# Expert groups in sweeps over all experts, with all weights resident and rows combined batch by batch

### What is the reference?

```python
x = x + 0.5 * ffn(layernorm(x))     # stage 0
x = x + attn(layernorm(x))          # conv, gates, recurrence over 512 tokens
x = x + 0.5 * ffn(layernorm(x))     # stage 1

def ffn(x):                          # T = 4096 tokens
    probs = softmax(x @ Wr.T)        # E = 8 experts
    scores, experts = top_k(probs, 2); scores /= scores.sum(-1)
    cap = 1280                       # 1.25 * T * 2 / E
    y_fb = gelu(x @ fw1 + fb1) @ fw2 + fb2
    for e in range(8):
        elig = (experts == e).any(-1) & ~fallback
        pos = cumsum(elig) - 1       # place in the expert, in token order
        # the first cap tokens: y[tok] += w * (gelu(x[tok] @ W1[e] + b1[e]) @ W2[e] + b2[e])
        # the others: y[tok] = y_fb[tok], and no later expert takes them
```

### Which lines change?

Groups now run in sweeps: sweep n holds the n-th group of each of the eight experts. The weights of all experts are loaded once at the start and stay in SBUF (split once, in stage 0); to make room the buffers of the expert stage share memory with those of the recurrence. There are 16 buffers for gathered rows instead of 5, and the gathers read their indices straight from `slot_tok`. For each batch VectorE computes how many sweeps it needs (`need`), and GpSimd waits for that many before it fetches the batch's rows, lower and upper together; the first two batches are fetched between the fallback's gathers and its Fori, and in stage 0 VectorE joins them inside the expert loop, after groups 36 and 38. `y_rows` is one tensor for both stages and is filled with zeros over all its 102 tiles, where before only the fallback's 22 tiles of two tensors were.

```diff
-PAIRS = E // 2
-GPP = 2 * GPE
+NG = GPE * E
+SWEEPS = GPE + 1
+EARLY = (NG - 4, NG - 2)
-XG = GPE
-NHI = 4
+XG = 16
+NACT = 3
...
+        def group(n):
+            sweep, e = divmod(n, E)
+            return e, e * TPE + sweep * GT
...
         def _(sp):
-            for s in range(2):
-                sp.dma_start(w_sb[s][:], w_ffn[s, :, :]).then_inc(w_in[s], 16)
-            sp.dma_start(r_sb[:], rows.partition_broadcast(P)).then_inc(recur_in, 16)
+            for e in range(E):
+                sp.dma_start(w_raw[e], w_ffn[e, :, 0:I]).then_inc(w_in[e], 16)
+                sp.dma_start(w_two[e][:], w_ffn[e, :, I:]).then_inc(w_in[e], 16)
+                if e == 1:
+                    sp.dma_start(r_sb[:], rows.partition_broadcast(P)).then_inc(recur_in, 16)
...
+                def swept(n):
+                    for s in range(2):
+                        sp.wait_ge(q.y_stored[s], y_filled(m) + 16 * n * E // 2)
+                    sp.sem_inc(sweeps, 1)
+
+                for n in range(NG):
+                    e, tile = group(n)
+                    sp.wait_ge(q.y_ready, n + 1)
+                    sp.dma_start(slots_of(y_rows, tile * P, GS), y_sb[n % 2]).then_inc(q.y_stored[n % 2], 16)
+                    if n > E and n % E == 1:
+                        swept(n // E)
+                swept(GPE)
...
-            half = FB_SLOTS // 2
-            for m in range(2):
-                for s in range(2):
-                    sp.dma_start(slots_of(y_rows[m], FB_TILE0 * P + s * half, half),
+            half = NST * P // 2
+            for s in range(2):
+                sp.dma_start(slots_of(y_rows, s * half, half),
...
         def _(po):
+                for n in range(NG):
+                    e, tile = group(n)
+                    if n >= XG:
+                        po.wait_ge(q.turned, n - XG + 1)
+                    for t in range(GT):
+                        po.indirect_dma_start(
+                            out=xg[n % XG][:, t, :], out_offset=None, in_=xn_rows[m],
+                            in_offset=bass.IndirectOffsetOnAxis(ap=slot_tok[:, tile + t:tile + t + 1], axis=0),
+                        ).then_inc(gathered[n % XG], 16)
...
+            def wait_rows(m, b):
+                n = po.value_load(need[0:1, b:b + 1], min_val=1, max_val=SWEEPS)
+                po.wait_ge(sweeps, n + m * SWEEPS)
+                hold()
...
+            def rows_for_out(b):
+                wait_rows(1, b)
+                for k in range(TOP_K):
+                    if b >= 2:
+                        po.wait_ge(yg_in[b % 2][k], landed_by(1, b - 2))
+                    for t in range(TB):
+                        fetch_row(1, b, k, t, back_rows[b * TOP_K + k], yg_in[b % 2][k])
...
+            for m, rows_of_batch in enumerate((rows_for_norm, rows_for_out)):
+                gather_slots(m, lambda: first_rows(m, rows_of_batch))
+                for b in range(2, B):
+                    rows_of_batch(b)
...
         # VectorE
+                for n in range(NG):
+                    if m == 0 and n + 2 < E:
+                        split_w(n + 2)
+                    if n + 2 < NG:
+                        take_x(n + 2)
+                    take_y(n)
+                    if m == 0 and n in EARLY:
+                        take(EARLY.index(n))
...
             moe_stage(0)
-            take(0)
             scale_x(0)
-            take(1)
...
             moe_stage(1)
-            dv.wait_ge(lo_in, 16 * NT)
             for b in range(B):
-                add_rows(lo_rows[b], 0, b).then_inc(lo_joined, 1)
-            dv.wait_ge(lo_joined, B)
-            with dv.Fori(0, B // NHI) as n:
-                for u in range(NHI):
-                    dv.wait_ge(hi_in[u], n * (16 * TB) + 16 * TB)
-                    add_rows(hi_rows[u], 1, n * NHI + u).then_inc(hi_joined, 1)
+                for k in range(TOP_K):
+                    dv.wait_ge(yg_in[b % 2][k], landed_by(1, b))
+                    if k:
+                        dv.wait_ge(join_step, B + b + 1)
+                    add_rows(back_rows[b * TOP_K + k], k, b).then_inc(joined if k else join_step, 1)
```

More of the change, by code:

```diff
@@ L55 @@
 N_PREP = 3 * 2 + 4 + 9
-assert TPE % GT == 0 and FB_SLOTS % GS == 0 and GPP % 2 == 0
+assert TPE % GT == 0 and FB_SLOTS % GS == 0 and E % 2 == 0
 C_B1 = 0
@@ L85, in macaron @@
         xn_rows = [nc.dram_tensor(f"xn_rows{m}", [T, D], F32).ap() for m in range(2)]
-        y_rows = [nc.dram_tensor(f"y_rows{m}", [NST * P, D], F32).ap() for m in range(2)]
+        y_rows = nc.dram_tensor("y_rows", [NST * P, D], F32).ap()
         ident = sb("ident", [P, P])
@@ L109, in macaron @@
         gate_w = sb("gate_w", [P, 3, NC_, P])
-        w_sb = [sb(f"w_sb{s}", [P, 2 * I]) for s in range(2)]
-        w_hi = [sb(f"w_hi{s}", [P, I], F32R) for s in range(2)]
-        w_lo = [sb(f"w_lo{s}", [P, I], F32R) for s in range(2)]
+        w_hi = [sb(f"w_hi{e}", [P, I], F32R) for e in range(E)]
+        w_lo = [sb(f"w_lo{e}", [P, I], F32R) for e in range(E)]
+        w_two = [sb(f"w_two{e}", [P, I]) for e in range(E)]
         w_fb = sb("w_fb", [P, 2 * I])
@@ L162, in macaron @@
         xgT_fb = sb("xgT_fb", [P, GS])
-        hT = [sb(f"hT{s}", [P, NI, GS]) for s in range(2)]
-        y_sb = [sb(f"y_sb{s}", [P, GT, D]) for s in range(2)]
+        y_rot = sb("y_rot", [P, 2, GT, D])
         idx_fb = [sb(f"idx_fb{s}", [P, GT], I32) for s in range(2)]
-        xg_fb = [sb(f"xg_fb{s}", [P, GT, D]) for s in range(2)]
-        back_hi = [sb(f"back_hi{u}", [P, TB], I32) for u in range(NHI)]
-        back_now = [sb(f"back_now{s}", [P, 2, TB], I32) for s in range(2)]
         yg = [sb(f"yg{s}", [P, 2, TB, D]) for s in range(2)]
-        act = [sb(f"act{s}", [P, NC_, S]) for s in range(2)]
+        act = [sb(f"act{s}", [P, NC_, S]) for s in range(NACT)]
         zs = [sb(f"zs{s}", [P, NC_, S]) for s in range(2)]
@@ L189, in macaron, with halves, rows_of @@
         y_err = sb("y_err", [P, NT])
-        mix = [sb(f"mix{c}", [P, S]) for c in range(NC_)]
         scan = [sb(f"scan{c}", [P, S]) for c in range(NC_)]
-        h_out = [sb(f"h_out{s}", [P, NC_, S]) for s in range(2)]
-        lo_rows = [v[:, h, :].rearrange("p (t d) -> p t d", d=D) for v in (*act, *zs) for h in range(NC_)]
-        hi_rows = [yg[s][:, k, :, :] for s in range(2) for k in range(TOP_K)]
+        def halves(v):
+            return [v[:, c, :] for c in range(NC_)]
+        def rows_of(v, n):
+            return v.rearrange("p (t d) -> p t d", d=D)[:, 0:n, :]
+        w_raw = [*halves(sig_i[0]), *halves(sig_i[1]), *halves(sig_h), *(v[:] for v in scan)]
+        xg = [rows_of(v[:, k, :].rearrange("p (h n) -> p h n", h=2)[:, h, :], GT)
+              for v in (total, seed, ninp, drive) for k in range(NC_) for h in range(2)]
+        hT = [v[:].rearrange("p c (k n) -> p (c k) n", n=GS) for v in (fgt, cand)]
+        y_sb = [y_rot[:, s, :, :] for s in range(2)]
+        xg_fb = [rows_of(act[2][:, 0, s * GS:(s + 1) * GS], GT) for s in range(2)]
+        xgT_fb = act[2][:, 1, 0:GS]
+        hot_b = [act[0][:, u, :].bitcast(F16).rearrange("p (j n) -> p j n", n=P) for u in range(2)]
+        hot_a, hot_t = ([v[:, u, 0:HOT * NST // 2].bitcast(F16).rearrange("p (j n) -> p j n", n=NST) for u in range(2)]
+                        for v in zs)
+        back_rows = [rows_of(h, TB) for v in (act[0], act[1], zs[0], zs[1], sig_f, sig_h, *sig_i) for h in halves(v)]
         bank = [ctx.enter_context(nc.psum_tensor(f"bank{b}", [P, 512], F32)) for b in range(8)]
@@ L221, in macaron @@
         wfb_in = sem("wfb_in")
-        w_in = [sem(f"w_in{s}") for s in range(2)]
+        w_in = [sem(f"w_in{e}") for e in range(E)]
+        w_split = sem("w_split")
+        gathered = [sem(f"gathered{u}") for u in range(XG)]
+        sweeps = sem("sweeps")
         made = sem("made")
@@ L227, in macaron @@
         xn_stored = [sem(f"xn_stored{u}") for u in range(NXN)]
[L228 to L232, removed]
         out_done = sem("out_done")
@@ L283, in macaron @@
             sem(n) for n in ("shifted", "expd", "match_ready", "match_counted", "over_known"))
[L284 to L288, removed]
+        fb_ready, fb_counted, fb_known, back_ready = (
+            sem(n) for n in ("fb_ready", "fb_counted", "fb_known", "back_ready"))
+        inv_done, idx_ready = (sem(n) for n in ("inv_done", "idx_ready"))
         yg_in = [[sem(f"yg_in{s}_{k}") for k in range(TOP_K)] for s in range(2)]
@@ L293, in macaron @@
         a_norm = NormSems(lambda name: sem(f"a_{name}"))
+        a_ln_var = sem("a_ln_var")
         a_xnT_ps = sem("a_xnT_ps")
@@ L322, in slots_of, with y_filled, landed_by, gathered_by @@
             return rows_ap[bass.ds(first, n), :].rearrange("(t p) d -> p t d", p=P)
[L324 to L330, removed]
+        def group(n):
+            sweep, e = divmod(n, E)
+            return e, e * TPE + sweep * GT
+        def y_filled(m):
+            return 0 if m else 16
+        def landed_by(m, b):
```

(185 more changed lines are left out.)

111 lines of the change are left out of this document (37 added, 74 removed).

### What does the profiler show before the change?

One profiled execution on the slowest core, in us unless ns is written; L12 is line 12 of the kernel. 1 busy time (PEld: TensorE's weight loads), 2 busy tenths in 40 slices (PEclk: granted clock), 3 DMA queues, 4 the chain that ended last, 5 costly groups with the idle time before them and its releaser, 6 DMA issues.

```text
span 699.5 us, 11063 instructions
## 1 busy us (share of the span) xinstructions
PE 486.3 (70%) x3256; PEld 408.1 (58%) x3256; DVE 369.3 (53%) x998; ACT 318.4 (46%) x689; POOL 309.0 (44%) x365
## 2 busy tenths in 40 slices
PE   1903599999994599999994661138999999960000
PEld 1902499999994244444452660128999999950000
DVE  5279344443332449999998835773444443312411
ACT  4706344444442388888875640253444444410000
POOL 4300676655525755541000000027765556577864
PEclk9999999999998699999998555557999999996555
DMA  8630144444333111110000210003543534322232
GB/s 270 205 113 0 36 108 124 112 109 108 109 88 100 53 34 31 34 30 16 0 1 0 62 60 0 0 8 68 116 111 111 99 112 111 79 77 57 60 90 79
DMA packets 57237, 52.15 MB, mean 75 GB/s; under 512 B 6960, under 2 KB 50096, under 8 KB 57072
## 3 DMA queue, kind: packets, MB, share of 16 engines
q1 hardware_dynamic: 47856, 32.55, 15.4%
q0 software_dynamic: 9344, 19.16, 12.9%
HBM read 31.76 MB, written 19.92 MB: 74 GB/s over the span
## 4 chain that ended last, share of the span: by engine, by line
PE 48%; DVE 25%; POOL 10%; issue 10%; DMA 3%; ACT 2%; DVEq 1%; POOLq 0%; SPq 0%; ACTq 0%
PE bank L1171 19%; PE bank L1162 5%; PE bank L1161 5%; PE bank L1163 5%; POOL yg L571 4%; PE bank L1099 3%; PE bank L1148 3%; DVE x_res L974 2%; PE bank L1224 2%; POOL act L558 2%; POOL zs L558 2%; DVE scan L1031 2%; DVE hot_a L891 2%; PE bank L1243 2%; DVE stats L754 2%
## 5 line engine op out<-in xcount | busy, mean ns | idle before, releaser
L649 ACT ACTIVATE hT<-bank,b_now 128x256 f32<-128x256 f32 x320 | 125.7, 475 | 160.1 <-PE bank L1163 160.0
L501 POOL DMA_INDIRECT xg<-xn_rows,idx_now x160 | 155.4, 971 | 89.7 <-PE bank L1148 48.3
L1171 PE MATMUL bank<-w_sb,hT 128*128 128x128 f32 x1280 | 155.3, 275 | 0.0
L1171 PEld LDWEIGHTS bank<-w_sb,hT 128*128 128x128 f32 x1280 | 149.3, 191 | 0.0
L940 DVE TENSOR_TENSOR y_sb<-bank,r_sb 128x256 f32<-128x256 f32 x80 | 34.0, 425 | 160.5 <-PE bank L1171 160.5
L1161 PE MATMUL bank<-x_hi,w_hi 128*128 128x256 f32 x320 | 97.9, 306 | 0.0
L1162 PE MATMUL bank<-x_lo,w_hi 128*128 128x256 f32 x320 | 90.9, 284 | 0.0
L1163 PE MATMUL bank<-x_hi,w_lo 128*128 128x256 f32 x320 | 90.8, 284 | 0.0
L528 POOL DMA_INDIRECT yg<-y_rows,back x64 | 63.6, 994 | 59.1 <-DVE x_res L974 25.8
L495 POOL COPY idx_now<-slot_tok 128x10 int32 (+1 forms) x16 | 3.4, 213 | 191.8 <-DVE slot_tok L895 191.7
L1162 PEld LDWEIGHTS bank<-x_lo,w_hi 128*128 128x128 f32 x320 | 62.0, 194 | 0.0
(11 more groups left out here) (195 smaller groups left out, 742.2 us busy)
## 6 DMA issues: line engine op xcount, KB each, us to landing
y_rows<-y_sb SPq DMA_DIRECT2D x82, 128.0 KB, 1.9
w_sb<-w_ffn SPq DMA_DIRECT2D x16, 512.0 KB
xn_rows<-xn SPq DMA_DIRECT2D x16, 256.0 KB, 2.3
y_rows<-zeros SPq DMA_DIRECT2D x4, 704.0 KB, 7.6
xg<-xn_rows,idx_now POOLq DMA_INDIRECT x160, 2.9
x_res<-x SPq DMA_DIRECT2D x4, 512.0 KB, 7.3
out<-x_res SPq DMA_DIRECT2D x8, 256.0 KB, 2.4
r_sb<-rows SPq DMA_DIRECT2D x1, 1152.0 KB, 9.1
```

Of the source, the lines that this page charges most:

```text
L501: po.indirect_dma_start(out=xg[u][:, t, :], out_offset=None, in_=xn_rows[m], in_offset=bass.IndirectOffsetOnAxis(ap=idx_now[s][:, u * GT + ...
L649: ac.activation(hT[s][:, c, :], ps_h[s][c], ACT.Gelu, bias=b1_now[e][:, c:c + 1]).then_inc(q.gelu_done, 1)
L1171: ins = pe.matmul(ps_y[s][:, t, :], hT[s][:, c, t * P:(t + 1) * P], w_sb[e][:, I + c * D:I + (c + 1) * D], start=(c == 0), stop=(c == NI - 1))
```

### How long did it take before?

| what | before |
|---|---|
| time, median of 3 | 702.4 us |
| the profiled execution: its own time / its span | 701.25 us / 699.5 us |
| TensorE busy, of the span | 486.3 us (70%) |
| VectorE busy | 369.3 us (53%) |
| ScalarE busy | 318.4 us (46%) |
| GpSimd busy | 309.0 us (44%) |
| row gathers `xg<-xn_rows`, x160, mean | 971 ns |
| additions to `x_res`, x96, mean | 345 ns |
| bytes moved by DMA | 52.15 MB |

### What did the forecast say?

TensorE's expert stretches were to keep their length and GpSimd's row fetches, one every 1.25 us, to set the end; 702.4 + 11 - 6 - 1 - 23 = 683 us, range 671 to 696.

### Did it help?

The edit saved 5.5% of the run time.

| | before | after |
|---|---|---|
| time, median (of 4 runs each) | 701.96 us | 663.32 us |
| lowest to highest | 701.24 to 703.01 us | 662.16 to 663.84 us |
| ratio, 95% interval | 1 | 0.9446 (0.9427 to 0.9465) |
| span of the profiled execution | 699.5 us | 661.2 us |
| TensorE / VectorE / ScalarE / GpSimd busy | 486.3 / 369.3 / 318.4 / 309.0 us | 484.7 / 362.0 / 316.8 / 295.4 us |

What follows compares the result with a forecast made beforehand.

Steps and rivals of the forecast that it cites:

- the stretches ahead of it: Everything before the last stage: +11 us at the start, -6 us before the recurrence, -1 us for stage 0's staging copy.
- The end, forecast at -23 us: Stage 1's tail, set by GpSimd's fetches every 1.25 us: last issue at 669 us instead of 692, -23 us.
- Eight register loads: In GpSimd's tail after the fallback's gathers: eight register loads add 8 us to the 64 row fetches, reaching 664 us.
- One blocked fetch: In the tail: 6 us allowed because one fetch took 6.79 us instead of 0.94 while VectorE added back to back.
- rival of 706 us: VectorE's 64 additions (17 us) block GpSimd, join gains nothing, zero fill costs 5 us: 706 us; chance of slower 0.06.
- The fallback's gathers: In stage 1: the 80 gathers end near 567 us, and the fallback's gathers take GpSimd to 576 us.
- The plain count: At the end: GpSimd issues one fetch every 1.25 us, so 64 row fetches take 80 us.
- The start, forecast at +11 us: Before stage 0: 3.1 MB more weights ahead of the first store of normalised rows, at 283 GB/s, cost 11 us.
- The gap ahead of the recurrence: After stage 0: joining batches 0 and 1 inside the expert loop saves about 9 of 18 us, stalls cost 3: -6 us.
- The zero fill: At the start: the larger zero fill (6.7 MB) ends before the first gathers and costs 0.
- The staging copy's loss of 1 us: Ahead of each stage's gathers the staging copy of indices goes, forecast as -1 us in stage 0.

### Why was the prediction wrong?

Forecast was 683 us in a range of 671 to 696; measured were 663.3 us. The direction and the main mechanism, an end set by how early GpSimd can issue its row transfers, held. The range did not: the last stage's gain was forecast at 23 us and measured at 36.6, and the stretches ahead of it were forecast to cost 4 us and gained 1.7.

**The main cause.** The kernel's end is set by GpSimd's issues of row transfers, 1.25 us each. Before, its first fetch of output rows came at 601.5 us, held back first by five gather buffers that tied it to TensorE, and then by the order expert by expert, in which rows are complete only when seven experts are stored. After, it comes at 572.8 us, in the midst of the matmuls, and from there GpSimd never waits. With fetches held in the changed kernel until all sweeps were stored, they started 42.0 us later, the span grew by 41.5 us and the kernel took 704.5 us: no gain left. With the gathers held to five groups ahead they started 21.4 us later, the span grew by 21.1 us and the kernel took 684.1 us. In the kernel before, gathers run ten groups ahead gave 698.6 us against 702.3 us, as GpSimd then stood idle for 21.3 us. So the early start, 28.7 us of the 38.3 between the two spans, needs both parts. Another 11.4 us come from the 64 fetches following each other faster, and 1.8 are given back after the last one.

**The end, forecast at -23 us, measured at -36.6.** This is the step that failed. The forecast let the gathers, the fallback's gathers and 64 fetches follow one another at 1.25 us each, and added time to that. It put the last issue at 669 us; it was at 651.9, and what it had beyond the plain count of issues was all too large:
- Eight register loads, taken as 8 us, a cost that no row of the kernel before had shown: nothing is seen of them. The pause between the last fetch of one batch and the first of the next is 0.30 us, as between any two.
- One blocked fetch, taken as 6 us: none was blocked. In the kernel before one took 6.79 us while VectorE made 32 additions without a break. In the changed kernel VectorE waits for its own additions after the first four and then after every eighth, and the longest fetch in that stretch took 1.01 us. Additions in runs of 20 and 24, put into the changed kernel, brought two fetches of 3.90 and 3.63 us and cost 4.2 us. So the block was real, and the forecast missed that the change itself had removed its cause. Its rival of 706 us, in which VectorE's 64 additions block GpSimd nearly throughout, failed by the same rows.
- The fallback's gathers made way for the first fetch at 572.8, not 576: 3 us, of which 2.5 are the gathers themselves (6.5 us where 9 were taken).

These are the 17 us between 669 and 651.9. Of them 1.7 came from ahead of the stage, and 1.8 were given back after the last issue (9.3 us to the end instead of 7.5, cause open), which leaves the 14 between -23 and -36.6.

The plain count, 64 fetches at 1.25 us, was right: 79.1 us from first to last, where before they took 90.6 with the blocked fetch (5.9 us more than a plain one) and eight staging copies of indices (0.72 us each, 5.8 us together).

The Trainium skill, "SBUF — State Buffer", section "SBUF: two separate sides", says that VectorE and GpSimd share a pair of ports as an exclusive lock held for a whole instruction. By the page a VectorE instruction with two inputs in SBUF, as these additions are, takes part in it only against a GpSimd instruction that reads SBUF, and a DMA issued from GpSimd stalls while VectorE runs an instruction in a two-port mode; which of the two would apply here, no run shows. The runs agree that a fetch stalls beside VectorE's additions, and show that the stall outlasts single additions 0.27 us apart: one fetch took 3.90 us instead of 0.94 and ended only after the run of 20 did, and none was held where the longest run was eight. That the ports are the reason is the page's word; no run here separates them from another shared part.

**The start, forecast at +11 us.** The forecast had the six further experts' weights delay the first store of normalised rows by their bytes, at 283 GB/s. The store does land later, at 28.3 instead of 21.4 us, and stage 0 starts 6.4 us later: a delay on the path, but a smaller one, and it comes about in two parts. 4.4 of the 6.8 us pass before the store is even issued, at 18.2 instead of 13.9 us: its rows are ready at 13.7 us in both kernels, but SyncE still has loads to issue, sixteen of weights instead of two, many of them 0.43 us each. The forecast had no term for that. The other 2.5 us are longer waiting from issue to landing (10.0 instead of 7.6 us). Whether the number of issues or their bytes set the sum was not tested. If it was the bytes, the mean rate was the wrong price: up to the landing 324 x 28.26 = 9.16 MB were moved after and 286 x 21.42 = 6.13 MB before, and 3.03 MB in 6.84 us are 443 GB/s for the added part, since the mean of the first 20 us has the slow beginning in it.

**The gap ahead of the recurrence, forecast at -9 with +3 for stalls.** The gap fell from 18.5 to 8.2 us (-10.3) and the expert loop grew by 2.7 us, 0.8 of it ahead of the first join: net -7.6 against -6. Nearly right. The zero fill, forecast to be hidden, is hidden: from 60 to 80 us, ahead of the first gather at 80.2, the DMA engines are busy for a share of only 0.09. The staging copy's loss of 1 us in stage 0 is within the 6.4 us above, and of 1 us in stage 1 within the -0.5 us.

### What carries over to other kernels?

Find the engine that sets the tail and count its instructions at the spacing that the timeline shows; an engine that never waits ends at count times spacing (147 steps of 1.25 us here), and extra terms for register loads or waits that are long satisfied have to be seen in the rows before they are added. An order that makes results complete early gains only if the engine that fetches them is free early too, and the reverse; of 39 us, the order with shallow gathering gave 18, some 12 of them from fetches that follow each other faster, and deep gathering without the order gave 4. When a rare slow instruction of the profile goes into a forecast, find what ran beside it and ask whether the change keeps that. When loads are added ahead of a transfer on the path, count the issuing engine's time for them as well as their bytes.

### What did the runs show of the hardware?

A fetch issued by GpSimd beside VectorE's additions can be held until an unbroken run of them has ended: runs of 20, 24 and 32 each held one fetch, for 3.6 to 6.8 us in all, and each of these ended 0.82 us after the run. With runs of at most eight, in the same place, the longest fetch took 1.01 us. Only a wait for VectorE's own additions made a break between them (0.45 us from start to start); a wait for rows that had long landed left the 0.27 us as they were.

The last sweep's gathers are slower than others. Busy time by stretch, kernel after, stage 0:

```profile
160.00:195.00 35.00, 34.62 (x303) 34.37 (x303) 11.80 (x30) 15.88 (x41) 26.46 (x29) 1.00 0.79 93
```

In the sweeps ahead of it (100 to 140 us) the same kernel's DMA engines were busy for a share of 0.35 at the same 93 GB/s, and in the same stretch of the kernel before for 0.40 at 109 GB/s. So they are busy twice as long for no more bytes; gathers that landed in 2.6 us at the stage's start took 4.3 us, and two stores of outputs took 6.43 and 8.88 us instead of 2.2. The fifth sweep holds each expert's last 256 slots. At most 8192 entries (two for each of 4096 tokens) fill 10240 slots, each expert's from its first on, so at least 2048 at the experts' ends are empty, and the kernel lets empty slots all name the same token, so that many transfers of this sweep may read one row. That this is the reason was not tested. It cost little: from the first group's second matmuls to the 37th's TensorE took 123.6 us (91.85 to 215.42) against 122.9 before (85.29 to 208.17).
